# Block-sparse attention and an expert FFN on one core: where the ones matmuls of a weighed step stand in TensorE's order

## The chip, the cores and the metric

The kernel runs on one core of one Trainium2 chip. The metric is the device time of one execution in microseconds; the time of a kernel is the median of several runs. The engines are named as the profile names them: PE (TensorE, matmuls), PEld (TensorE's weight loads, which have their own row in the profile), DVE (VectorE), ACT (ScalarE), POOL (GpSimd) and SP (SyncE, which issues DMAs).

## The reference, cut to what matters

Two blocks, each with a residual and a layer norm around it. The change stands in the attention part of the first one.

```python
# x: [2, 2048, 1024]; 32 query heads of 32, 8 key/value heads (4 query heads share one)
q, k, v = split(layernorm(x) @ w_qkv.T + b_qkv);  q, k = rope(q), rope(k)
scores = einsum('bqhd,bkhd->bhqk', q, k) / 32
scores = where(causal block-sparse mask, scores, min)   # local 16 blocks of 64, every 8th block beyond
probs = softmax(scores);  ctx = einsum('bhqk,bkhd->bqhd', probs, v)
x = x + layernorm(ctx @ w_dense.T + b_dense)
x = x + layernorm(ffn(layernorm(x)))    # base matmul + LoRA of 8 experts, top 2
```

The softmax needs, for each query and head, the maximum of the scores, the exponents, their product with v, and **their sum** over the keys. The sum is what the ones matmuls serve.

## The kernel before, in words

The kernel has three stages: the projections (`project`, up to about 620 us), the attention (`attend`, to about 2260 us) and the output projection with the FFN (`finish`). All that follows is in `attend`.

**Units and steps.** A unit is 512 queries of one batch and one group of four heads; there are 64 (`UNITS`), four for each of the 16 pairs of batch and group. I call the four units of a pair a period, and number them 0 to 3 as the program does (`w % UPB`). A unit is a list of steps (`slots`, made from the table `PLAN` by `phases_of`): a step takes one or two tiles of 128 keys against up to 512 queries, for all four heads. Units 0, 1, 2 and 3 have 3, 7, 9 and 10 steps, 464 in all.

**What a step does.** PE makes its scores, transposed, one matmul (or two, one per key tile) for each head into one of three PSUM banks `ps_s` (L1379); ACT takes the exponents of each head into one of four buffers `probs` (L1297); POOL zeroes what the mask takes away, where needed (L1206, L1211); PE multiplies by v into `ps_o`, four heads side by side, each in 32 columns of the array (`weigh_v`, L1399). The sum over keys is made in one of three ways, by the step's role in `PLAN`: the first two steps are `TAKEN` (POOL adds them into `total`, L1224), `POOLED` steps are added to `total` by POOL (L1238), and `WEIGHED` steps are summed by PE: a matmul of `probs` with a 32-column matrix of ones into `ps_sum`, again four heads side by side (`sum_slot`, L1408). Units 1, 2 and 3 have 2, 3 and 4 `WEIGHED` steps. Each one but unit 3's last is followed by a `POOLED` step of the same unit. At each unit's second step `sum_total` does the same for the previous unit's `total`.

**The maxima of later units.** Between the scores PE also makes the plain scores of units further on ("chunks", `chunk_matmuls`, L142, L149, L151) into a ring of three PSUM banks `ps_m` (two of them are called `ps_d` in the profile), from which DVE takes maxima (L228, L235, L239). When a unit's chunks are through, DVE forms `neg_max` (L250), PE transposes it (`turn_row`, L1366), ACT copies it to `max_row` (L1262), and a DMA puts it under the queries as a further row. `place_maxima` sets which chunks and rows stand in which step, from estimated times.

**PE's order**, written out in the loop at L1450. Iteration k first transposes a row if there is one, then interleaves the four heads' scores of step k+1 with the chunks, and then does the products of step k. I call the latter the burst of step k: the v matmuls, and for a `WEIGHED` step the ones matmuls right behind them:

```python
                mm = weigh_v(k)
                if slots[k][2] == WEIGHED:
                    mm = sum_slot(k)
                if w > 0 and k == phase0[w] + 1:
                    mm = sum_total(w - 1)
                mm.then_inc(weighed, 1)
```

`ahead` says whether a chunk stands before or after each head's scores. The semaphore `weighed` counts steps whose products are done; ACT waits for it at L1291 before it overwrites the `probs` buffer of four steps earlier, and at L1267 and L1274 before it copies `ps_o` and `ps_sum` out. In the last unit, pieces of the output projection (`context.dense`, L874) stand where the chunks would.

Of the kernel before, what the change touches and what calls it, by code (L numbers as in the profile page):

```python
# [120 lines left out]
UNITS = BATCH * GROUPS * UPB  # L121
# [770 lines left out]
def place_maxima(phases):  # L892

    times, first_at = [], []
    for w in range(UNITS):
        first_at.append(len(times))
        times += [phase_time(pieces) for pieces, _ in phases[w % UPB]]
    began = [0.0, *itertools.accumulate(times)]
    cost = [[chunk_time(w % UPB, *c) for c in CHUNKS[w % UPB]] for w in range(UNITS)]
    done = [0, *itertools.accumulate(sum(costs) for costs in cost)]  # L900
    led = sum(cost[w][c] for what, w, c in LEAD if what == "chunk")
    due = [(0.0, led), (began[2] - 0.01, done[2])]
    due += [(began[first_at[w] - 3] - 0.01, done[w + 1]) for w in range(2, UNITS)]

    hull = []
    for point in due:
        while hull and point[0] <= hull[-1][0]:
            hull.pop()
        while len(hull) > 1 and ((hull[-1][1] - hull[-2][1]) * (point[0] - hull[-2][0])
                                 <= (point[1] - hull[-2][1]) * (hull[-1][0] - hull[-2][0])):  # L910
            hull.pop()
        hull.append(point)
    at = lambda c: next(a[0] + (b[0] - a[0]) * (c - a[1]) / (b[1] - a[1])
                        for a, b in zip(hull, hull[1:]) if c <= b[1] + 1e-6)

    slots, k = [[] for _ in times], 0
    for w in range(UNITS):
        total = done[w]
        for c, costs in enumerate(cost[w]):
            total += costs  # L920
            if ("chunk", w, c) in LEAD:
                continue
            time = at(total)
            while k + 1 < len(times) and began[k + 1] <= time:
                k += 1
            slots[k].append(("chunk", w, c))
        if ("row", w, 0) not in LEAD:
            slots[k + 1].insert(0, ("row", w, 0))
    return slots, first_at


TAKEN, POOLED, WEIGHED = "first of the sum", "added by GpSimd", "summed by TensorE"
# [31 lines left out]
def attend(nc, ident, q_hi, q_lo, k_hi, k_lo, v_in, o_out, sum_out, w_dense, w_all, wd, wa, context, lead,  # L964
# [6 lines left out]
    items_in, phase0 = place_maxima(PHASES)  # L971
# [3 lines left out]
    slots = [(w, *PHASES[w % UPB][k - phase0[w]]) for k, w in enumerate(unit_of)]  # L975

    def keys_of(piece, role):

        key, start, mid, end, at = piece
        return slice(P // 2 if mid == start and role == WEIGHED else 0, P)  # L980
# [23 lines left out]
    with ExitStack() as ctx:  # L1004
# [31 lines left out]
        weighed = sem("weighed")  # L1036
# [41 lines left out]
        def _(sp):  # L1078
# [9 lines left out]
            def stage_weights(j):  # L1088

                src, dst, _, _, _ = job_parts(j)  # L1090
                if j > 0:
                    sp.wait_ge(w_low, j)
                sp.dma_start(dst, src).then_inc(w_staged, 16)

            def keep_split(j):
                _, _, _, _, kept = job_parts(j)
                sp.wait_ge(w_low, j + 1)
                if kept:
                    for k in range(2):
                        sp.dma_start(kept[k].bitcast(F32), wa_sb[k][:].bitcast(F32)).then_inc(wa_stored, 16)  # L1100
# [250 lines left out]
        def _(pe):  # L1351
# [31 lines left out]
            def weigh_v(gs):  # L1383


                w, pieces, role = slots[gs]
                if fix0[gs + 1] > fix0[gs]:
                    pe.wait_ge(fix_done, fix0[gs + 1])
                if gs == phase0[w]:
                    if w % UPB == 0:  # L1390
                        pe.wait_ge(lead.v_in[w // UPB % 2], (w // UPB // 2 + 1) * 16)
                    if w > 0:
                        pe.wait_ge(o_done, w)
                pe.wait_ge(exp_done, (gs + 1) * QPG)
                for piece in pieces:
                    key, start, mid, end, at = piece
                    keys = keys_of(piece, role)
                    for h in range(QPG):
                        mm = pe.matmul(ps_o[h * HD:(h + 1) * HD, start:end], v_sb[w // UPB % 2][keys, key, :],  # L1399
                                       probs[gs % 4][keys, h, at:at + end - start], start=(gs == phase0[w]),  # L1400
                                       stop=(gs + 1 == phase0[w + 1] and piece is pieces[-1]),
                                       skip_group_check=True, tile_position=(keys.start, h * HD))
                return mm

            def weigh_ones(source, keys, start, end, at, first, last):

                for h in range(QPG):
                    mm = pe.matmul(ps_sum[h * HD:(h + 1) * HD, start:end], ones[keys],  # L1408
                                   source[keys, h, at:at + end - start],
                                   start=first, stop=last, skip_group_check=True,  # L1410
                                   tile_position=(keys.start, h * HD))
                return mm

            summed = [False] * UNITS

            def sum_slot(gs):
                w, pieces, role = slots[gs]
                for piece in pieces:
                    _, start, _, end, at = piece
                    if not summed[w] and w > 0:  # L1420
                        pe.wait_ge(sum_done, w)
                    mm = weigh_ones(probs[gs % 4], keys_of(piece, role), start, end, at, not summed[w], False)
                    assert summed[w] or (start, end) == (0, TG)
                    summed[w] = True
                return mm

            def sum_total(w):
                pe.wait_ge(added, added_by[phase0[w + 1] - 1])
                if not summed[w] and w > 0:
                    pe.wait_ge(sum_done, w)  # L1430
                return weigh_ones(total[w % 2], slice(0, P), 0, TG, 0, not summed[w], True)

            def maxima(some):
                for what, w, c in some:
                    if what == "row":
                        turn_row(w)
                    else:
                        chunk(w, c)

            def burst(k):  # L1440

                _, pieces, role = slots[k]
                return sum(end - start for _, start, _, end, _ in pieces) * (2 if role == WEIGHED else 1)
# [6 lines left out]
            for k, w in enumerate(unit_of):  # L1450
                tiles = [(k + 1, h) for h in range(QPG if k + 1 < NPH else 0)]
                rows = [item for item in items_in[k] if item[0] == "row"]
                some = items_in[k][len(rows):]
                if k == phase0[1]:
                    pe.wait_ge(ones_set, 2)
                maxima(rows)
                fill_at = k - phase0[UNITS - 1] - DENSE_FROM
                fill = [0] * (QPG + 1)
                if fill_at >= 0:
                    share = NPH - phase0[UNITS - 1] - DENSE_FROM  # L1460
                    fill = [DENSE * (fill_at * QPG + n) // (share * QPG) for n in range(QPG + 1)]
                if fill_at == 0:
                    pe.wait_ge(reduced, CHUNK0[-1])
                    pe.wait_ge(row_done, UNITS)
                done = 0
                ahead = not rows and (k == 0 or burst(k - 1) >= 2 * TG)
                for n, (gs, h) in enumerate(tiles):
                    if ahead:
                        upto = n * len(some) // len(tiles) + 1
                        maxima(some[done:upto])  # L1470
                    scores(gs, h)
                    if not ahead:
                        upto = (n + 1) * len(some) // len(tiles)
                        maxima(some[done:upto])
                    done = upto
                    if fill[n + 1] > fill[n]:
                        context.dense(pe, 0, 0, fill[n], fill[n + 1])
                maxima(some[done:])
                if not tiles:
                    context.dense(pe, 0, 0, fill[0], fill[QPG])  # L1480
                mm = weigh_v(k)
                if slots[k][2] == WEIGHED:
                    mm = sum_slot(k)
                if w > 0 and k == phase0[w] + 1:
                    mm = sum_total(w - 1)
                mm.then_inc(weighed, 1)
            sum_total(UNITS - 1).then_inc(weighed, 2)
            pe.wait_ge(context.ident_in, 16)
# [427 lines left out]
```

## Time and profile before

| | us |
|---|---|
| median of 3 runs | 3116.89 |
| lowest, highest run | 3116.46, 3119.44 |
| the profiled execution | 3118.96 |
| its span | 3117.3 |
| PE busy in the span | 3046.2 (98%) |
| DVE, POOL, ACT busy | 2030.2 (65%), 1720.1 (55%), 1332.5 (43%) |

In a timeline row the first two numbers are the start and the length in us; then come engine, line, operation, output<-input, shapes, and the count of instructions merged into the row. In brackets at its end stands the idle time of that engine ahead of it and what ended it. A matmul of this kernel on plain float32 data in 32 columns leaves two records, so that the four of a burst read x8. Two matmuls overlap in the array, so what one costs is read from the distance of its start to the next start, not from its length.

### The profile page before, as it was taken

How to read it: one execution, taken by the hardware profiler on the slowest of the kernel's cores; microseconds unless marked ns; L12 is line 12 of the kernel's file. 1: busy time of each engine (PE TensorE's matmuls, PEld its weight loads, DVE VectorE, ACT ScalarE, POOL GpSimd, SP SyncE). 2: the span in 40 equal slices, each digit the busy share in tenths (PEclk: the TensorE clock that was granted, in tenths of full speed). 3: DMA queues.
4: the chain of work that ended last, by engine and by line, in shares of the span. 5: the costliest groups of instructions: out<-in, count | busy, mean ns of one | idle time of the engine just before them, and what ended most of it. 6: DMA issues, size and time to landing. Idle time of an engine off the chain costs nothing. (4 is left out here: it accounts for less than half of the span.)

```text
span 3117.3 us, 51111 instructions
## 1 busy us (share of the span) xinstructions
PE 3046.2 (98%) x18752; PEld 2170.1 (70%) x18752; DVE 2030.2 (65%) x4935; ACT 1332.5 (43%) x2535; POOL 1720.1 (55%) x1042
## 2 busy tenths in 40 slices
PE   6999999999999999999999999999989999999997
PEld 5888888755555555555555555555589999999997
DVE  7767776676666666666666666676256655555554
ACT  3222222256666666666666666666511111111111
POOL 2222222268888887888888888888722222222221
PEclk9999999999999999999999999999999999999998
DMA  5333333413213222232212321322253333222321
GB/s 178 120 119 115 127 122 107 132 43 92 59 39 80 69 72 54 57 78 73 64 46 63 92 59 46 79 66 68 75 160 85 85 81 82 82 81 82 81 82 41
DMA packets 214042, 259.94 MB, mean 83 GB/s; under 512 B 48160, under 2 KB 131616, under 8 KB 213792
## 3 DMA queue, kind: packets, MB, share of 16 engines
q1 hardware_dynamic: 213792, 256.68, 29.0%
q8 instruction: 149, 2.44, 0.3%
q14 instruction: 101, 0.83, 0.1%
HBM read 165.85 MB, written 90.24 MB: 82 GB/s over the span
## 5 line engine op out<-in xcount | busy, mean ns | idle before, releaser
L1297 ACT ACTIVATE probs<-ps_s 128x512 f32<-128x512 f32 (+2 forms) x1856 | 946.9, 577 | 507.6 <-PE ps_s L1379 473.0
L1238 POOL TENSOR_TENSOR total<-total,probs 128x2048 f32<-128x2048 f32 (+6 forms) x288 | 811.3, 2817 | 27.5 <-POOL total L1238 2.8
L1379 PE MATMUL ps_s<-qp,kp 97*128 97x512 f32 (+3 forms) x2368 | 760.7, 365 | 4.4 <-DMA qp<-max_row 2.1
L1379 PEld LDWEIGHTS ps_s<-qp,kp 97*128 97x128 f32 x2368 | 428.1, 191 | 283.4 <-ACT probs L1297 145.4
L235 DVE CUSTOM_DVE_ANT_0 masked<-ps_d,mask_diag 128x512 bf16<-128x512 f32 (+3 forms) x667 | 422.0, 638 | 171.4 <-PE ps_d L142 170.7
L1399 PE MATMUL ps_o<-probs,v_a 128*32 128x512 f32 (+7 forms) x4736 | 474.9, 493 | 8.0 <-POOL probs L1206 6.4
L142 PE MATMUL ps_d<-kp,qp 96*128 96x512 f32 (+3 forms) x1178 | 461.7, 395 | 1.9
L239 DVE TENSOR_REDUCE part_max<-ps_d 128x1 f32<-128x512 f32 (+2 forms) x511 | 318.8, 624 | 153.7 <-PE ps_d L142 151.3
L1593 POOL TENSOR_TENSOR single<-single 128x1 f32<-128x1 f32 x96 | 53.0, 552 | 549.9 <-DVE single L1676 549.9
L497 POOL TENSOR_TENSOR swapped<-swapped,cos_sin 128x512 f32<-128x512 f32 x80 | 126.9, 1586 | 352.8 <-DVE swapped L601 352.8
L1206 POOL TENSOR_SCALAR_AFFINE_SELECT probs<-probs 128x512 f32<-128x512 f32 x256 | 161.5, 637 | 233.6 <-ACT probs L1297 233.6
L1224 POOL TENSOR_TENSOR total<-probs 128x1536 f32<-128x1536 f32 (+1 forms) x64 | 275.7, 4308 | 23.8 <-ACT probs L1297 19.0
L142 PEld LDWEIGHTS ps_d<-kp,qp 96*128 96x128 f32 x1178 | 223.9, 191 | 80.3 <-DVE part_max L235 35.1
L235 DVE CUSTOM_DVE_ANT_0 masked<-ps_m,mask_diag 128x512 bf16<-128x512 f32 (+3 forms) x335 | 213.7, 638 | 88.9 <-PE ps_m L142 87.2
L693 PE MATMUL ps_qk<-xt_hi,wqk_hi 128*128 128x512 f32 x640 | 256.8, 401 | 2.3 <-DVE xt_lo L565 2.1
L693 PE MATMUL ps_qk<-xt_hi,wqk_lo 128*128 128x512 f32 x640 | 254.1, 397 | 0.0
L693 PE MATMUL ps_qk<-xt_lo,wqk_hi 128*128 128x512 f32 x640 | 253.4, 396 | 0.0
L142 PE MATMUL ps_m<-kp,qp 96*128 96x512 f32 (+3 forms) x586 | 231.3, 395 | 0.7
L541 ACT ACTIVATE raw<-ps_qk,bqk 128x512 f32<-128x512 f32 x80 | 55.0, 688 | 382.6 <-PE ps_qk L693 375.7
L1399 PEld LDWEIGHTS ps_o<-probs,v_a 128*32 128x32 f32 (+1 forms) x4736 | 105.5, 108 | 158.7 <-issue 59.4
L239 DVE TENSOR_REDUCE part_max<-ps_m 128x1 f32<-128x512 f32 (+3 forms) x251 | 156.3, 623 | 71.9 <-PE ps_m L142 70.8
L874 PE MATMUL ps_d<-wd_hi,ctx_lo 128*128 128x512 f32 x512 | 203.1, 397 | 0.0
(158 smaller groups left out, 5318.9 us busy)
## 6 DMA issues: line engine op xcount, KB each, us to landing
qp<-q_hi SPq DMA_DIRECT2D x128, 256.0 KB, 3.9
xin<-x_dram SPq DMA_DIRECT2D x32, 512.0 KB, 4.1
q_hi<-hi SPq DMA_DIRECT2D x64, 256.0 KB, 2.0
q_lo<-lo SPq DMA_DIRECT2D x64, 256.0 KB, 2.3
qp<-q_lo SPq DMA_DIRECT2D x64, 256.0 KB, 4.5
o_all<-o_sb SPq DMA_DIRECT2D x64, 256.0 KB, 2.7
ctx_t<-o_all SPq DMA_DIRECT2D x32, 512.0 KB, 6.4
inv<-inv_sums SPq DMA_DIRECT2D x128, 128.0 KB, 6.1
```

The costliest lines, as they stand in the source:

```text
L142: return pe.matmul(bank[:, 0:width], query(h), k[0:3 * HD, start:start + width], start=True, stop=True)
L235: dve.tensor_tensor_reduce(self.masked[c // n_seg % 2][:, 0:width], bank[:, 0:width], self.mask_diag[:, 512 - width:512], 1.0, NEG, ALU.ad ...
L239: dve.reduce_max(part_max[:, h * TPG + tl, seg:seg + 1], bank[:, 0:segments[seg][1]], AX.X).then_inc(self.reduced, 1)
L497: pool.tensor_tensor(swapped[r % 2][:], swapped[r % 2][:], cos_sin[j][:, 1, :], ALU.mult).then_inc(sin_done, 1)
L693: mm = pe.matmul(ps_qk[(j * QK_TILES + r) % 4][:], w[:, k, r * P:(r + 1) * P], x_t[j][:, k, :], start=(k == 0 and part == 0), stop=(k == K ...
L874: mm = pe.matmul(bank, parts[x_part][:, k, :], weights[w_part][:, k, cols], start=(j == 0), stop=(last and j == 3 * KC - 1))
L1206: pool.affine_select(out=p, in_=p, compare_op=ALU.is_ge, fill=0.0, base=0, pattern=[[0, QPG], [1, P]], channel_multiplier=-1).then_inc(fix ...
L1224: pool.tensor_tensor(into[:, :, start:TG], probs[gs % 4][:, :, start:TG], probs[(gs + 1) % 4][:, :, start:TG], ALU.add).then_inc(added, 1)
L1238: pool.tensor_tensor(into, into, probs[gs % 4][:, :, at:at + end - start], ALU.add).then_inc(added, 1)
L1297: act.activation(probs[gs % 4][:, h, cols], ps_s[tile % 3][:, cols], ACT.Exp).then_inc(exp_done, 1)
L1379: mm = pe.matmul(ps_s[tile % 3][:, at:at + end - start], kp[w // UPB % 2][0:3 * HD + 1, key * P:(key + 1) * P], qp[w % 4][0:3 * HD + 1, h, ...
L1399: mm = pe.matmul(ps_o[h * HD:(h + 1) * HD, start:end], v_sb[w // UPB % 2][keys, key, :], probs[gs % 4][keys, h, at:at + end - start], star ...
```

## The change

The ones matmuls of a `WEIGHED` step leave its burst. They are put on the list `late` and issued in the next iteration, after the second of its four heads' scores (and the chunks that stand with them). Only a `WEIGHED` step that is its unit's last keeps them in the burst. `sum_total` stays where it is. The step's count on `weighed` comes with the ones matmuls.

```diff
-            summed = [False] * UNITS
+            summed, late = [False] * UNITS, []
...
                         upto = (n + 1) * len(some) // len(tiles)
                         maxima(some[done:upto])
                     done = upto
+                    if n == 1 and late:
+                        sum_slot(late.pop()).then_inc(weighed, 1)
                     if fill[n + 1] > fill[n]:
                         context.dense(pe, 0, 0, fill[n], fill[n + 1])
                 maxima(some[done:])
                 if not tiles:
                     context.dense(pe, 0, 0, fill[0], fill[QPG])
+                if late:
+                    sum_slot(late.pop()).then_inc(weighed, 1)
                 mm = weigh_v(k)
+                if w > 0 and k == phase0[w] + 1:
+                    mm = sum_total(w - 1)
+                if slots[k][2] == WEIGHED and k + 1 < phase0[w + 1]:
+                    late.append(k)
+                    continue
                 if slots[k][2] == WEIGHED:
                     mm = sum_slot(k)
-                if w > 0 and k == phase0[w] + 1:
-                    mm = sum_total(w - 1)
                 mm.then_inc(weighed, 1)
```

Only PE's order changes. Here it is at two places. The first is PE in a unit 3, from the burst of its step 3 (`WEIGHED`) to that of step 4; `ps_o` is the v product, `ps_sum` the ones product, `ps_s` the scores, `ps_d`/`ps_m` with `kp,qp` the chunks. Before:

```order
L1399 MATMUL ps_o<-probs,v_a 32x512 x4
L1408 MATMUL ps_sum<-probs,ones 32x512 x4
L142 MATMUL ps_d<-kp,qp 128x384
L1379 MATMUL ps_s<-qp,kp 128x512
L142 MATMUL ps_d<-kp,qp 128x512
L1379 MATMUL ps_s<-qp,kp 128x512
L142 MATMUL ps_m<-kp,qp 128x384
L1379 MATMUL ps_s<-qp,kp 128x512
L142 MATMUL ps_d<-kp,qp 128x512
L1379 MATMUL ps_s<-qp,kp 128x512
L142 MATMUL ps_d<-kp,qp 128x384
L1399 MATMUL ps_o<-probs,v_a 32x512 x4
```

And with the change:

```order
L1399 MATMUL ps_o<-probs,v_a 32x512 x4
L142 MATMUL ps_d<-kp,qp 128x384
L1379 MATMUL ps_s<-qp,kp 128x512
L142 MATMUL ps_d<-kp,qp 128x512
L1379 MATMUL ps_s<-qp,kp 128x512
L1408 MATMUL ps_sum<-probs,ones 32x512 x4
L142 MATMUL ps_m<-kp,qp 128x384
L1379 MATMUL ps_s<-qp,kp 128x512
L142 MATMUL ps_d<-kp,qp 128x512
L1379 MATMUL ps_s<-qp,kp 128x512
L142 MATMUL ps_d<-kp,qp 128x384
L1399 MATMUL ps_o<-probs,v_a 32x512 x4
```

The four ones matmuls moved behind two chunks and two heads' scores; nothing else moved.

The second is PE in a unit 2, after the burst of step 5 (`WEIGHED`), where the next iteration begins with a row transpose (L1366). Before:

```order
L1399 MATMUL ps_o<-probs,v_a 32x512 x4
L1408 MATMUL ps_sum<-probs,ones 32x512 x4
L1366 MATMUL ps_d<-ident_lead,neg_max 16x128
L1379 MATMUL ps_s<-qp,kp 128x256
L1379 MATMUL ps_s<-qp,kp 128x192
L142 MATMUL ps_d<-kp,qp 128x128
L1379 MATMUL ps_s<-qp,kp 128x256
L1379 MATMUL ps_s<-qp,kp 128x192
L142 MATMUL ps_m<-kp,qp 128x128
L142 MATMUL ps_d<-kp,qp 128x128
```

And with the change:

```order
L1399 MATMUL ps_o<-probs,v_a 32x512 x4
L1366 MATMUL ps_d<-ident_lead,neg_max 16x128
L1379 MATMUL ps_s<-qp,kp 128x256
L1379 MATMUL ps_s<-qp,kp 128x192
L142 MATMUL ps_d<-kp,qp 128x128
L1379 MATMUL ps_s<-qp,kp 128x256
L1379 MATMUL ps_s<-qp,kp 128x192
L142 MATMUL ps_m<-kp,qp 128x128
L142 MATMUL ps_d<-kp,qp 128x128
L1408 MATMUL ps_sum<-probs,ones 32x512 x4
```

Here the transpose stands right behind the v matmuls, and the ones matmuls nine instructions later.

## Rows read from the trace of the kernel before

**Rows 1.** The page: the span, and the busy time of each engine.
```profile
span 3117.3 us, 51111 instructions
PE 3046.2 (98%) x18752; PEld 2170.1 (70%) x18752; DVE 2030.2 (65%) x4935; ACT 1332.5 (43%) x2535; POOL 1720.1 (55%) x1042
```
**Rows 2.** Busy time in a stretch: PE, PEld, DVE, ACT, POOL, PEclk, DMA, GB/s.
```profile
1000.00:1400.00 400.00, 397.61 (x2810) 222.78 (x2801) 275.12 (x743) 253.19 (x514) 332.82 (x193) 1.00 0.26 66
```
**Rows 3.** Timeline of PE, a unit 3, steps 2 and 3: start, length.
```profile
1519.39 1.06 PE L1399 MATMUL ps_o<-probs,v_a 128*32 128x512 f32 x8
1520.38 0.50 PE L1379 MATMUL ps_s<-qp,kp 97*128 97x512 f32 x1
1520.72 0.28 PE L142 MATMUL ps_m<-kp,qp 96*128 96x256 f32 x1
1520.84 0.39 PE L1379 MATMUL ps_s<-qp,kp 97*128 97x512 f32 x1
1521.07 0.40 PE L142 MATMUL ps_d<-kp,qp 96*128 96x512 f32 x1
1521.31 0.40 PE L1379 MATMUL ps_s<-qp,kp 97*128 97x512 f32 x1
...
1521.99 0.39 PE L142 MATMUL ps_m<-kp,qp 96*128 96x512 f32 x1
1522.31 1.06 PE L1399 MATMUL ps_o<-probs,v_a 128*32 128x512 f32 x8
1523.19 1.04 PE L1408 MATMUL ps_sum<-probs,ones 128*32 128x512 f32 x8
1524.16 0.44 PE L142 MATMUL ps_d<-kp,qp 96*128 96x384 f32 x1
1524.44 0.40 PE L1379 MATMUL ps_s<-qp,kp 97*128 97x512 f32 x1
```
**Rows 4.** Timeline of PE and PEld in a unit 2: weight loads around bursts.
```profile
1192.57 0.30 PEld L1379 LDWEIGHTS ps_s<-qp,kp 97*128 97x128 f32 x2 [0.84 <-ACT probs L1297]
1192.57 0.47 PE L1379 MATMUL ps_s<-qp,kp 97*128 97x384 f32 x2
...
1195.51 0.13 PEld L1408 LDWEIGHTS ps_sum<-probs,ones 128*32 128x32 f32 x4 [0.30 <-issue]
1195.93 1.04 PE L1408 MATMUL ps_sum<-probs,ones 128*32 128x512 f32 x8
```
**Rows 5.** Timeline of the same place: the burst of step 5, neg_max, the transpose.
```profile
1195.05 1.06 PE L1399 MATMUL ps_o<-probs,v_a 128*32 128x512 f32 x8
...
1196.08 0.22 DVE L250 TENSOR_REDUCE neg_max<-part_max 128x16 f32<-128x64 f32 x1
...
1196.90 0.28 PE L1366 MATMUL ps_d<-ident_lead,neg_max 128*16 128x128 f32 x1
```
**Rows 6.** Waits of PEld, 620 to 2200 us: total us, times, longest.
```profile
PEld ps_s L1379 <- ACT probs L1297: 134.7, 214, 0.8
...
PEld ps_d L142 <- DVE part_max L235: 34.7, 78, 0.8
```
**Rows 7.** Timeline of PE in a unit 1 (step 4) and a unit 2 (step 6).
```profile
1166.91 0.49 PE L1379 MATMUL ps_s<-qp,kp 97*128 97x512 f32 x1
...
1167.24 0.39 PE L142 MATMUL ps_d<-kp,qp 96*128 96x512 f32 x1
...
1198.02 0.28 PE L142 MATMUL ps_d<-kp,qp 96*128 96x128 f32 x1
...
1198.20 0.38 PE L142 MATMUL ps_m<-kp,qp 96*128 96x256 f32 x1
...
1198.42 0.37 PE L1379 MATMUL ps_s<-qp,kp 97*128 97x256 f32 x2
```
**Rows 8.** The chain that ended last, between attention and FFN.
```profile
2265.64 4.71 SPq L864
...
2274.45 16.02 DMA wa_lo<-wa_kept_lo
```

## The prediction

> **What bounds the kernel now.** I began with the page: PE is busy 98% of the span and no other engine over 65% [rows 1]. That is an average over three stages, so next I took the busy time by stretches in the attention, where the change stands. In a typical 400 us of it PE is busy 397.6 us at full granted clock (2.4 GHz), POOL 333, DVE 275, ACT 253 [rows 2]. The reader is to see that PE bounds this stage by throughput: there are some 2 us in 400 without a matmul in flight. Whether the "busy" time is well used, however, the busy share does not tell, since matmuls overlap. For that I read the distances between starts in the timeline [rows 3, 4].
>
> Three distances matter there. Inside a run of scores and chunks a 512-column matmul costs 0.24 us (1521.07 to 1521.31), a 256-column one 0.12 (1520.72 to 1520.84). A burst of four v matmuls costs 0.99 us until the next scores start (1519.39 to 1520.38). With ones matmuls behind them the v part costs 0.88 (1522.31 to 1523.19) and the ones part 0.97 (to 1524.16), 1.85 together. So in the burst the ones matmuls add only 1.85 - 0.99 = **0.86 us**.
>
> The edges of a burst cost too. The last chunk ahead of one takes 0.32 us (1521.99 to 1522.31) where 0.24 is usual: 0.08 to get in. The first scores behind one take 0.34 (1520.38 to 1520.72), again 0.10 too much; the 384-column chunk at 1524.16 takes 0.28, by the same measure about 0.10 over the 0.18 of its columns. And the last pass in a burst is longer than the others, which is inside the 0.99.
>
> Why, is seen at the weight loads [rows 4]. Inside a burst the load of the ones begins at 1195.51, 0.42 us before the matmul it serves, behind the running one. The load of the first scores after a burst begins at 1192.57, together with its matmul, after 0.84 us without any load. The full-width loads are not drawn ahead over a burst of 32-column matmuls. The Trainium skill has two rules that pull in different directions here. One says that TensorE has a reorder window of 64 instructions that "pulls LDWEIGHTS ahead of in-flight MATMULs" (TensorE: Matmul & The Clock Gate, the table at its top). By it alone the edges would cost nothing and the move would be free. The other says that a change of the tiling mode, as against a change of tile, drains the engine (TensorEngine Tiling (Array Packing), Key Properties); the 0.84 us without a load side with that one.
>
> **The change, part by part.**
>
> *What moves.* In each period of four units 2 + 3 + 3 = 8 bursts lose their ones matmuls (unit 3's fourth `WEIGHED` step is its last and keeps them), so 8 x 16 = 128 moves, of four or (one in eight, two pieces of together 448 columns) eight matmuls. No engine gets an instruction more or less, no DMA moves, and SP's and POOL's queues are as they were.
>
> *The ones matmuls as a burst of their own.* They leave a place where they cost 0.86 us. They now stand between a chunk or scores and another one, so they cost what a lone burst of the same form does: 0.99, plus 0.08 to get in, plus 0.10 on the first matmul behind it: 1.17. The v matmuls' burst keeps its own two edges. Difference: 1.17 - 0.86 = 0.31, read to two digits; I take **0.32 us** a move, since the ordinary 512-column distance is rather 0.235 than 0.24 (1520.84 to 1521.07 is 0.23). 128 x 0.32 = **+41 us**. For the two-piece moves I take the same as an estimate, since only the edges count. All of it is on the path, because PE has no idle time to put it in [rows 2], and the work after the attention follows it: the chain goes through SP's issue of the FFN's weights and their 16 us transfer, which begin only when the attention is over [rows 8].
>
> *A new wait: the row transpose behind a short burst.* In unit 2, step 5, DVE finishes `neg_max` at 1196.08 + 0.22 = 1196.30, and PE comes to the transpose at 1196.90 [rows 5]. Without the ones matmuls it comes at 1195.05 + 0.99 = 1196.04, and has to wait until about 1196.35: 0.3 us, with all of PE's queue behind it. Once a period: 16 x 0.3 = **+5 us**. The two other rows that follow a `WEIGHED` burst have their `neg_max` earlier. Bounds: 0 (if PE's own lateness grows by then) and 0.4.
>
> *Waits that may go.* In the middle of an iteration ACT and DVE now get about a microsecond in which PE makes nothing for them. What is there to gain? PEld waited for ACT 214 times, 134.7 us in sum, and for DVE's L235 34.7 us [rows 6]. But most of the long ones are the 0.84 us behind bursts, as in rows 4, whose releaser is only the semaphore that came last. What costs PE is seen in its distances. In unit 1, step 4, the scores at 1166.91 take 0.33 instead of 0.24, since they waited for a free bank; in unit 2, step 6, a 128-column chunk takes 0.18 (1198.02 to 1198.20) and a 256-column one 0.22 instead of 0.12 (to 1198.42), waiting for DVE [rows 7]. The ones matmuls will stand near both, and I let them take away 0.1 and 0.2 us there, and 0.1 at others like them: 0.4 us a period, **-6 us**. Bounds: nothing, and about 0.6 us a period (10 us) if every such wait next to a moved burst goes.
>
> *The count on `weighed` comes later.* Step k's count arrives in the middle of iteration k+1. ACT wants it before the exponents of step k+4, whose scores are made in iteration k+3; more than one iteration (about 3 us) is left. The copies of `ps_o` and `ps_sum` wait for counts of a unit's last step or later, which did not move. The ones matmuls' own wait for `sum_done`, the copy of the previous sum, now comes later and so is easier. Cost nothing; the cover is that iteration.
>
> *Sum*: 41 + 5 - 6 = **+40 us**. Against the profiled execution (3118.96) that is 3159; the median of the runs before, 3116.89, is 2 us below it, so for the median I forecast **3157 us**.
>
> **The rivals.**
>
> *Faster: the middle feeds ACT and DVE, and a change of mode is covered.* The mechanism is at the places of rows 7: scores and chunks come in two short runs rather than one, so the three banks of each ring are never full and PE's loads are never late. For it: the burst of 1.85 us leaves ACT and DVE idle. Against it: the edges of 0.08 and 0.10 us are at every burst I read, long and short, with a wait around or without. It decides if the edges together cost less than the waits return, which by the bound of 0.6 us in 8 moves is 0.08 us a move. With free edges and all the waits gone the time is 3117 - 10 = 3107. By the reorder window the Trainium skill would have this one; that sentence is all its weight. Chance 0.08, half of it for the full price and half for a time within 6 us of the kernel before, where part of the edges stays.
>
> *Half cost.* Part of the 0.32 is hidden, because PE at the moved place would have waited for a bank anyway, or the lone ones burst is entered with its weights loaded. The entry and the first full matmul behind (0.18) could go, and the longer last pass (0.13) stay: 128 x 0.14 = 18 us, less the 6 of waits: 3117 + 12 = 3129; with only half of the edges gone 3141. Chance 0.13 for something between 3125 and 3141.
>
> *Dearer: the interruption breaks more.* The chunks and scores behind the moved burst start late together, and DVE, with four chunks in one iteration of 3 us, falls behind at the following short burst. Another 0.15 us a move would be 19 us: 3176. For it: DVE and PE nearly balance in the short iterations. Against it: a period's DVE work is 275 of 400 us [rows 2], and each moved burst gives it a pause. Chance 0.08.
>
> *It does not do what it says*: some of the 128 stay in the burst. The order of the built kernel shows them moved, so I give that nothing.
>
> **How the numbers follow.** My own case has 0.71; its range is 3145 to 3168, from the bounds of the small terms (0 to 6, 0 to 10) and 0.02 us either way on each move. The range that should hold the time 8 times in 10 takes in the upper part of the half-cost case and the near part of the dearer one: 3136 to 3172. About 0.2% (6 us) is what a measurement of this kernel can tell from no change. Faster by more than that: 0.04, one half of the first rival. Within it: 0.04, the other half. Slower: 0.92, from the three others.
>
> **What would show it.** In the profile of the changed kernel: a start distance of about 0.99 us from the moved ones to the next full-width matmul, 0.32 for the 512-column matmul ahead, 0.34 for the one behind; the v burst of a `WEIGHED` step at 0.99 instead of 0.88 + 0.97. The transpose of unit 2's step 6 preceded by a wait for `neg_max`. The attention longer by all 40 us, project and finish unchanged. I am wrong if the matmul behind the moved burst starts within 0.9 us, or if a period, four units from burst to burst, does not grow by some 2.5 us.

## The result, and the profile after

| | before | changed |
|---|---|---|
| median, us | 3118.16 | 3159.57 |
| lowest, highest run | 3116.46, 3119.53 | 3157.93, 3162.92 |
| span of the profiled execution | 3117.3 | 3156.8 |

The changed kernel is slower: 1.0132 times the time of before, 95% interval 1.012 to 1.0144. That is 41 us.

The page of the changed kernel, its first lines, against [rows 1]:

```profile
span 3156.8 us, 51111 instructions
PE 3077.2 (97%) x18752; PEld 2145.8 (68%) x18752; DVE 2039.3 (65%) x4935; ACT 1344.7 (43%) x2535; POOL 1719.4 (54%) x1042
```

The instructions are as many as before on every engine. Between the first v burst and the last the attention grew by 41.8 us in the profiled executions (1637.2 to 1679.0); the stages ahead of it and behind it took no more than before. The same 400 us stretch as in [rows 2] (columns: PE, PEld, DVE, ACT, POOL busy, PEclk, DMA, GB/s):

```profile
1000.00:1400.00 400.00, 396.65 (x2762) 213.67 (x2761) 270.33 (x738) 250.31 (x503) 323.22 (x193) 1.00 0.26 66
```

PE is as busy as before (396.65 against 397.61) at the same full clock, and gets 2762 matmul records done where it did 2810. This is the point to learn from: most of the loss is not in idle time. It is in the distances. Here is PE's timeline at the place of [rows 3], a unit 3, from the v matmuls of step 3 (start, length, then the instruction):

```profile
1544.20 0.39 PE L142 MATMUL ps_m<-kp,qp 96*128 96x512 f32 x1
1544.52 1.07 PE L1399 MATMUL ps_o<-probs,v_a 128*32 128x512 f32 x8
1545.51 0.45 PE L142 MATMUL ps_d<-kp,qp 96*128 96x384 f32 x1
1545.79 0.40 PE L1379 MATMUL ps_s<-qp,kp 97*128 97x512 f32 x1
1546.03 0.40 PE L142 MATMUL ps_d<-kp,qp 96*128 96x512 f32 x1
1546.27 0.39 PE L1379 MATMUL ps_s<-qp,kp 97*128 97x512 f32 x1
1546.59 1.07 PE L1408 MATMUL ps_sum<-probs,ones 128*32 128x512 f32 x8
1547.58 0.45 PE L142 MATMUL ps_m<-kp,qp 96*128 96x384 f32 x1
1547.87 0.40 PE L1379 MATMUL ps_s<-qp,kp 97*128 97x512 f32 x1
...
1548.57 0.34 PE L142 MATMUL ps_d<-kp,qp 96*128 96x384 f32 x1
1548.84 0.64 PE L1399 MATMUL ps_o<-probs,v_a 128*32 128x512 f32 x4
```

The v matmuls take 0.99 us to the next full-width one, the ones matmuls again 0.99 (1546.59 to 1547.58). The scores ahead of the ones take 0.32 (1546.27 to 1546.59) and the 384-column chunk behind them 0.29. From burst to burst it is 1548.84 - 1544.52 = 4.32 us, against a mean of 4.00 for this step before (table below). Each piece has the size that a lone burst had before.

The second place, the transpose after unit 2's step 5, timeline of PE, PEld and DVE, against [rows 5]:

```profile
1208.43 1.06 PE L1399 MATMUL ps_o<-probs,v_a 128*32 128x512 f32 x8
...
1209.46 0.22 DVE L250 TENSOR_REDUCE neg_max<-part_max 128x16 f32<-128x64 f32 x1
1209.74 0.09 PEld L1366 LDWEIGHTS ps_d<-ident_lead,neg_max 128*16 128x16 f32 x1 [1.15 <-DVE neg_max L250]
1209.74 0.28 PE L1366 MATMUL ps_d<-ident_lead,neg_max 128*16 128x128 f32 x1 [0.24 <-DVE neg_max L250]
```

PE reaches the transpose at about 1209.42 (1208.43 + 0.99) and stands until 1209.74, with nothing in flight for 0.24 us. The list of PE's own waits in the attention (us in total, times, longest) has two lines for `neg_max` that the kernel before had not among its waits, one for each name of the bank that the transpose writes:

```profile
PE ps_o L1399 <- POOL probs L1206: 6.3, 30, 0.5
PE ps_d L1366 <- DVE neg_max L250: 3.5, 11, 0.6
PE ps_s L1379 <- DMA qp<-max_row: 2.1, 1, 2.1
PE ps_m L1366 <- DVE neg_max L250: 2.0, 6, 0.8
```

To see where a whole period grew, I took the starts of the v bursts from both traces and formed, for each step, the mean distance to the next step's v burst over 14 of the 16 periods (all but the first and the last). The ones matmuls that are moved out of a step's burst stay within this distance, so it grows by what the move costs:

```
step (unit, index)    before   changed   difference
1,3                   3.797    4.032     +0.235
1,5                   3.765    4.033     +0.268
2,3                   3.915    4.266     +0.351
2,5                   3.958    4.559     +0.600
2,6                   2.824    2.782     -0.042
2,7                   3.659    3.985     +0.327
3,3                   4.000    4.323     +0.322
3,5                   4.187    4.491     +0.304
3,7                   4.048    4.361     +0.313
the 20 others                            within 0.010
a period              101.09   103.77    +2.68
```

The eight steps that lost their ones matmuls grew, one of them by twice as much, and no other did. 16 x 2.68 = 43 us; the measured difference is 41, and the last period grew by 1.6 us only.

### The profile page after: what moved, and what is told of

The parts are those of the page before. It is cut to its first block and busy times, and to the rows that moved or that the text cites. A ratio compares the mean times of both kernels' runs of the same rounds, so it can differ in the third digit from the quotient of the medians.

```text
span 3156.8 us, 51111 instructions
## 1 busy us (share of the span) xinstructions
PE 3077.2 (97%) x18752; PEld 2145.8 (68%) x18752; DVE 2039.3 (65%) x4935; ACT 1344.7 (43%) x2535; POOL 1719.4 (54%) x1042
## 5 line engine op out<-in xcount | busy, mean ns | idle before, releaser
L1297 ACT ACTIVATE probs<-ps_s 128x512 f32<-128x512 f32 (+2 forms) x1856 | 959.0, 575 | 571.5 <-PE ps_s L1379 532.5
L874 PE MATMUL ps_d<-wd_hi,ctx_hi 128*128 128x512 f32 x512 | 199.8, 390 | 2.5 <-PEq L1004 2.5
```

The source lines that it names most:

```text
L874: mm = pe.matmul(bank, parts[x_part][:, k, :], weights[w_part][:, k, cols], start=(j == 0), stop=(last and j == 3 * KC - 1))
L1297: act.activation(probs[gs % 4][:, h, cols], ps_s[tile % 3][:, cols], ACT.Exp).then_inc(exp_done, 1)
```

## The experiments

Seven ask what the cost belongs to, three whether it can be turned round. Differences in a step are from the same table as above, made for each kernel. Each kernel was measured together with the kernel before, whose median was 3117.10 to 3118.24 us in these series; the ratios are to it. By an edge pair I mean what a burst costs on its way in and out together, the 0.32 us of the prediction.

**e1: late, but in the next step's burst.** The block in the middle is taken out, so that the late ones matmuls are issued right ahead of the next step's v matmuls:

```diff
-                    if n == 1 and late:
-                        sum_slot(late.pop()).then_inc(weighed, 1)
```

> The moved ones matmuls are issued at the end of the next iteration, right ahead of that step's v matmuls, so they are late by a whole step but share a burst with them. Edge theory (each burst of 32-column matmuls costs about 0.32 us of edges, and nothing else in the move costs): the number of bursts is that of the kernel before, so the time is 3118 within 6 us, and the period of four units is 101.1 us. Rival (the delay itself costs, through the probs buffers or through the bursts' uneven lengths): slower than before by 10 us or more. Rival (relief of ACT and DVE matters): below 3112. The wait of the row transpose after unit 2's step 5 should stay in part, since the burst of step 5 is short here too: up to 5 us.

Measured 3129.17 us, ratio to before 1.0035 (1.0021 to 1.0049). So three quarters of the 41 us are gone though the ones matmuls come even later than in the changed kernel: lateness by itself is not most of the cost. But it is 11 us over before: more than I allowed the edge theory, and by its number in the band of the rival, that the delay costs. The trace has steps 2,5 at +0.389 and 3,7 at +0.133, two of the three `WEIGHED` steps of a period that stand ahead of a transpose; the others nearly cancel with the steps behind them. A period is 101.55 us against 101.09. PE's waits for `neg_max` are there again:

```profile
PE ps_d L1366 <- DVE neg_max L250: 3.6, 11, 0.6
...
PE ps_m L1366 <- DVE neg_max L250: 2.1, 6, 0.8
```

**e9b: as e1, without the steps ahead of a transpose** (1,3, 2,5 and 3,7).

```diff
-                if slots[k][2] == WEIGHED and k + 1 < phase0[w + 1]:
+                if slots[k][2] == WEIGHED and k + 1 < phase0[w + 1] and "row" not in [item[0] for item in items_in[k + 1]]:
```

> As e1 (ones matmuls late, but in the next step's burst), except that steps ahead of a row transpose keep theirs, 80 of the 128 moved. If e1's 11 us were the transpose's wait alone: the time of the kernel before, 3118 within 4 us, and no step's distance off by over 0.05 us except in pairs that cancel. Rival (lateness itself costs): over 3122.

Measured 3119.47 us, ratio 1.0008 (0.9999 to 1.0016); the period is 101.05 us against 101.09. With as many bursts as before and no transpose behind a shortened one the move costs nothing that can be measured, and gains nothing either. The ones matmuls are late and still four narrow ones here, so neither the delay nor their number makes the 0.32 us. (e9, the same experiment with a condition that fails where a step has no chunk, gave no result.)

**e2: only unit 3's steps are moved.**

```diff
-                if slots[k][2] == WEIGHED and k + 1 < phase0[w + 1]:
+                if slots[k][2] == WEIGHED and k + 1 < phase0[w + 1] and w % UPB == 3:
```

> Only unit 3's three WEIGHED steps are moved (48 of the 128). Edge theory: 48 x 0.32 = 15 us over the kernel before, 3133. Rival (a cost once per unit or period, or one that grows with all moves together): not in proportion, 3118 to 3125 or over 3140.

Measured 3132.09 us, ratio 1.0047 (1.0035 to 1.006): 14 to 15 us for 48 moves, 0.3 each. The steps 3,3, 3,5 and 3,7 grew by 0.314, 0.303 and 0.320, all others by no more than 0.012. The cost goes with the number of moves: 48 of them make 14 to 15 us, 128 make 41.

**e3: all but unit 2's step 5.**

```diff
-                if slots[k][2] == WEIGHED and k + 1 < phase0[w + 1]:
+                if slots[k][2] == WEIGHED and k + 1 < phase0[w + 1] and (w % UPB, k - phase0[w]) != (2, 5):
```

> Unit 2's step 5 keeps its ones matmuls in the burst, the other 112 moves stay. Theory with the wait for neg_max: 16 x (0.32 + 0.28) = 10 us faster than the changed kernel, 3150; the step's distance from burst to burst falls by 0.6 us. Rival (no wait behind the transpose, all steps cost alike): 16 x 0.32 = 5 us faster, 3155.

Measured 3149.43 us, ratio 1.0104 (1.0091 to 1.0118), 10 us under the changed kernel; the step is back at +0.002. PE's waits for `neg_max` fall from 5.5 us in 17 times to 1.0 in 2, both in the first period:

```profile
PE ps_m L1366 <- DVE neg_max L250: 0.7, 1, 0.7
PE ps_d L1366 <- DVE neg_max L250: 0.3, 1, 0.3
```

**e5 and e6: the same work without a change of the array's form.** In place of the four 32-column ones matmuls of each tile stands one matmul over the full array, in the middle (e5) or in the burst (e6). Both leave out the sums of heads 1 to 3 in `WEIGHED` steps and add head 0's instead, over all 128 keys of a tile.

```diff
+                if wide:
+                    return pe.matmul(ps_sum[:, start:end], ones_wide[:], source[:, 0, at:at + end - start],
+                                     start=first, stop=last, skip_group_check=True)
```

and for e6 `if False:` in place of the condition for `late.append(k)`.

> In place of the four 32-column ones matmuls of a WEIGHED step stands one full-width matmul of head 0's probabilities with a 128 x 128 matrix of ones, in float32 as before, in the middle of the next iteration as in the changed kernel. What is left out: the sums of heads 1 to 3 (and of head 0's upper half of keys nothing is taken away) in WEIGHED steps. Theory (the edges come with the change between four 32-column tiles and the full array): no edges at the moved place; the matmul costs its streaming time of 0.86 us, and the time is that of the same matmul in the burst (e6) within 6 us, both near 3118. Rival (any break in the run of scores and chunks, or the change between the number formats of scores and ones, makes the edges): e5 is 35 to 45 us slower than e6.

> The same full-width ones matmul in the burst, right behind the v matmuls, as in the kernel before; it leaves out the same sums. Both theories: near the kernel before (3118), since the array changes its form once on the way in and once on the way out in either case, and the one matmul streams as long as the four did. It is the base for e5.

Measured: e5 3122.15 us, ratio 1.0007 (0.9998 to 1.0017); e6 3123.86 us, ratio 1.0016 (1.0007 to 1.0025). So e5 is not slower than its base e6, where the rival had it 35 to 45 us slower. Standing in the middle costs nothing once the matmul uses the full array, although its data are plain float32 between scores and chunks of the type float32r, as those of the narrow ones are (the profile prints f32 for both). The timeline of e5 (PE, the same place of a unit 3) shows it:

```profile
1524.22 0.39 PE L1380 MATMUL ps_s<-qp,kp 97*128 97x512 f32 x1
1524.45 1.02 PE L1409 MATMUL ps_sum<-probs,ones_wide 128*128 128x512 f32 x2
1524.91 0.74 PE L142 MATMUL ps_m<-kp,qp 96*128 96x384 f32 x1
1525.49 0.40 PE L1380 MATMUL ps_s<-qp,kp 97*128 97x512 f32 x1
```

The scores ahead take the ordinary 0.23 (0.32 in the changed kernel). From the start of the ones to the second matmul behind them it is 1.04 us, of which the 384-column chunk is 0.18, so the ones cost 0.86: the price that they had inside a burst. In the changed kernel the same stretch is 1547.87 - 1546.59 = 1.28. 0.09 + 0.24 = 0.33 a move. In e5 step 2,5 is still 0.318 longer, about the wait for `neg_max` by itself. The few us that e6 has over before stand in the three steps with a transpose behind the ones matmul (1,3, 2,5 and 3,7: +0.100, +0.096, +0.085).

**e4: the totals move too.** The ones matmuls of the previous unit's `total` leave step 1's burst as well:

```diff
                 mm = weigh_v(k)
                 if w > 0 and k == phase0[w] + 1:
-                    mm = sum_total(w - 1)
+                    late.append(k)
+                    continue
```

> The changed kernel, and the ones matmuls of the 63 previous units' totals leave the burst of step 1 and stand in the middle of the next iteration too. Edge theory: 63 x 0.32 = 20 us more than the changed kernel, 3180; the first of the new distances is 0.3 us longer in units 0 to 3 alike. Rival (the cost belongs to the WEIGHED steps, to their probs buffers or to where POOL stands): no more than 5 us.

Measured 3175.01 us, ratio 1.0181 (1.0167 to 1.0195): 15 us over the changed kernel, not 20. The rival is out, since these are no `WEIGHED` steps. But the steps did not pay alike: against before, 1,1 has +0.328, 2,1 +0.317, 3,1 +0.117, and 0,1 nothing (-0.014). At both exceptions PE had been late for another reason before. In unit 0 the burst that follows had waited for POOL's masking. Here is its first matmul and the chunk ahead of it in the kernel before, and then in e4:

```profile
1452.44 0.39 PE L142 MATMUL ps_d<-kp,qp 96*128 96x512 f32 x1
1453.05 0.42 PE L1399 MATMUL ps_o<-probs,v_a 128*32 128x256 f32 x4 [0.21 <-POOL probs L1206]
...
1479.27 0.40 PE L142 MATMUL ps_d<-kp,qp 96*128 96x512 f32 x1
1479.60 0.64 PE L1399 MATMUL ps_o<-probs,v_a 128*32 128x256 f32 x8
```

The distance fell from 0.61 to 0.33 us, and this paid for the edges. In unit 3 it was no wait for POOL: the last two chunks of the step took 0.65 us up to the burst (1518.74 to 1519.39), of which the ordinary distances and the edge make 0.44, and 0.45 in e4 (1547.97 to 1548.42). PE's waits in the attention of e4, where the changed kernel had 6.3 us in 30 times:

```profile
PE ps_o L1399 <- POOL probs L1206: 2.8, 16, 0.2
```

The 15 times that are gone are those of unit 0; the others are at unit 1's first step and stay. So an edge is hidden, in whole or in part, where PE was late for another reason.

**e7: fewer bursts.** If an edge pair costs 0.32 us, the kernel before has 464 of them, one for each burst. Here a step's burst is held back by an iteration and issued with the next one's:

```diff
+            def hold(k):
+                last = phase0[unit_of[k] + 1] - 1
+                return (last - k) % 2 == 1 and not any(item[0] == "row" for item in items_in[k + 1])
...
-                mm = weigh_v(k)
-                if slots[k][2] == WEIGHED:
-                    mm = sum_slot(k)
-                if w > 0 and k == phase0[w] + 1:
-                    mm = sum_total(w - 1)
-                mm.then_inc(weighed, 1)
+                if hold(k):
+                    held.append(k)
+                    continue
+                for kk in (*held, k):
+                    mm = weigh_v(kk)
+                    if slots[kk][2] == WEIGHED:
+                        mm = sum_slot(kk)
+                    if w > 0 and kk == phase0[w] + 1:
+                        mm = sum_total(w - 1)
+                    mm.then_inc(weighed, 1)
+                held.clear()
```

> The kernel before, with bursts put together: a step's v and ones matmuls are held back by one iteration and issued in one burst with the next step's, where the two are of one unit and no row transpose stands between them. That is 10 steps a period, 160 in all. Edge theory: each burst saved gives back what a move cost, 160 x 0.32 = 51 us, less waits in the longer run of scores and chunks: eight chunks at DVE's 0.61 us against eight scores and chunks in 3.8 us, with three banks in the ring, so little; 3068, and anything from 3060 to 3085 speaks for it. Rival (edges are cheap when the run is long, or the rings of three banks make PE wait as long as is saved): 3110 or more.

Measured 3102.77 us, ratio 0.9952 (0.9939 to 0.9966): 15 us faster than before, so it beats both kernels, and far short of the 51. Step by step the pair 2,7 and 2,8 gives back its full 0.32 us a period, the pair 1,5 and 1,6 0.24, unit 3's four pairs 0.31 together, and the pairs 0,1 and 0,2, 1,1 and 1,2, and unit 2's first two (together) nothing. That is 0.87 us a period, 14 us. The weight loads at the end of such a run say why (PEld, timeline of e7; in brackets the idle time ahead and its releaser):

```profile
1181.50 0.19 PEld L1379 LDWEIGHTS ps_s<-qp,kp 97*128 97x128 f32 x1
1181.95 0.19 PEld L142 LDWEIGHTS ps_d<-kp,qp 96*128 96x128 f32 x1 [0.27 <-DVE part_max L235]
1182.06 0.19 PEld L1379 LDWEIGHTS ps_s<-qp,kp 97*128 97x128 f32 x1
1182.56 0.19 PEld L142 LDWEIGHTS ps_m<-kp,qp 96*128 96x128 f32 x1 [0.30 <-DVE part_max L239]
```

Towards the end of eight scores and eight chunks without a burst the ring of three banks is full, and the last chunks go at DVE's pace. My expectation had counted the three banks as enough slack; they are not.

**e8: also across a transpose**, `return (last - k) % 2 == 1`.

> As e7, also where a row transpose stands between the two steps: 13 steps a period, 208 in all. Edge theory alone: 3118 - 67 = 3051. With the wait for neg_max (the transpose then follows the last chunk at once, with nothing of PE's between): three times a period 1 us or more is lost, 48 us, so slower than e7 by 15 to 35 us. Rival (no such wait): 15 us faster than e7.

Measured 3176.27 us, ratio 1.0187 (1.0173 to 1.0201), 74 us slower than e7 and not 15 to 35. PE waited for `neg_max` 33 times:

```profile
PE ps_d L1366 <- DVE neg_max L250: 17.9, 22, 1.6
...
PE ps_m L1366 <- DVE neg_max L250: 9.0, 11, 1.5
```

That is 27 us of standing: after the first period not three waits each but two, one of 1.2 to 1.6 us at the transpose between 2,5 and 2,6 and one of 0.2 at that between 1,3 and 1,4. A second effect came with it that I had not thought of: the granted clock. In the same 400 us it was 0.97, where before and e7 have 1.00:

```profile
1000.00:1400.00 400.00, 390.71 (x2719) 222.33 (x2719) 262.61 (x730) 245.72 (x500) 321.32 (x190) 0.97 0.24 61
```

The lower clock comes right after the long wait. Here is such a place: the transpose, and two stretches around it (columns as in [rows 2]):

```profile
1116.48 0.28 PE L1366 MATMUL ps_m<-ident_lead,neg_max 128*16 128x128 f32 x1 [1.28 <-DVE neg_max L250]
...
1115.00:1119.00 4.00, 2.72 (x18) 2.50 (x17) 2.80 (x15) 2.22 (x6) 3.38 (x3) 0.83 0.01 4
1119.00:1123.00 4.00, 4.00 (x36) 1.41 (x35) 0.78 (x4) 0.32 (x1) 2.76 (x4) 0.74 0.00 0
```

The v part of the next burst takes 1.71 us there (1119.14 to 1120.85), where that of the burst ahead of the wait took 0.88 (1109.99 to 1110.87). In e8 the granted clock is 0.95 from 620 to 1000 us and 0.97 from 1000 to 2200, in e7 0.97 and 1.00. As an estimate, PE loses 0.02 x 380 + 0.03 x 1200 = 44 us by that, which is more than the 27 us of standing. What the 48 further saved bursts give back and what the chunks of the longer runs wait for I did not split. It fits that of the 4.2 us by which a period of e8 is longer than one of e7, 3.6 stand at the pair 2,5 and 2,6.

**e10: the other pairing**, `return k < last and (last - k) % 2 == 0 and not any(...)`, the rest as in e7.

> As e7, but the pairs of each unit begin one step earlier or later: unit 0 holds step 0, unit 1 steps 0, 2, 4, unit 2 steps 0, 2, 4, 6, unit 3 steps 1, 3, 5; 11 a period, 176 in all. In e7 a saved burst gave back its 0.3 us only where the step had fewer or smaller chunks, and about nothing where eight full chunks stand in a row. If that is DVE's pace with three banks, this pairing does about as e7 does, 3098 to 3112. If pairs with the unit's first step are worse (its chunks are full ones everywhere), 3112 to 3125. Edge theory without rings: 3118 - 56 = 3062.

Measured 3119.32 us, ratio 1.0005 (0.9996 to 1.0014), in the second of the expected bands, that of the reason that pairs with a unit's first step are the worse ones: 177 saved bursts (one more than I had counted), and nothing won. Which pairs are put together decides, not how many. The reason is not borne out by the steps. Against before, from the end of one burst to the end of the next, the pairs with a first step give -0.01 (0,0 and 0,1, with the step behind them), -0.19 (1,0 and 1,1) and +0.10 us (2,0 and 2,1). What eats the gain are the pair 1,2 and 1,3 with +0.27 and unit 3's three pairs with +0.26, +0.25 and +0.19; the pairs 2,4 and 2,5 and 2,6 and 2,7 give back 0.21 and 0.33. What PE waits for in the losing pairs stays open.

## Why the prediction was right

It said 3157 us, with 3145 to 3168 for its own case; 3159.57 was measured, 41 us over before where it had summed up 40.

*What bounds the kernel.* PE by throughput, with next to no idle time to hide an edge in: seven steps paid between 0.235 and 0.351 us each, and e2 a proportional share; from the other side it is shown by e4, where the edges vanished at one step and shrank at another, both of which had slack.

*The edges, 0.32 us a move, +41 us.* Seven steps grew by 0.235 to 0.351, the eighth by about 0.32 after its wait; e2 gives 0.3 a move, and the changed kernel against e5 0.33 at one place. That they come from the change between 32-column tiles and the full array is what the runs show together: e5 and e6 rule out any interruption and the number format, e9b the delay and the four matmuls as such. The drain that the Trainium skill states for a change of the tiling mode (TensorEngine Tiling (Array Packing), Key Properties) agrees with e5. By the reorder window of the Trainium skill alone (TensorE: Matmul & The Clock Gate, the table at its top), as the prediction took it, the changed kernel would have had the time of before; it was 41 us above. The part of the cost that is the drain, and the part that is the weights' load behind it, these runs don't separate.

*The new wait, +5 us.* In its place and of its size: 5.5 us in 17 waits, of which 15 stand at unit 2's step 5, mostly 0.24 or 0.28 us each, and are gone in e3; step 2,5 has 0.28 over an edge pair, and in e5 the wait stands alone.

*Waits that may go, -6 us.* This term was too large. What the steps show below 8 x 0.32 + 0.28 = 2.84 us a period is 0.16 us, so under 3 us in all: 0.08 and 0.05 at steps 1,3 and 1,5, and 0.04 at 2,6. Against it 2,3 grew by 0.03 more than an edge pair. The 0.1 us in unit 1, step 4, came about, as the 0.08 at 1,3. The 0.2 us in unit 2 did not, and this is the part that the prediction had wrong: the two chunks at 1198.02 to 1198.42 (0.40 us) do take only 0.25 now (1212.00 to 1212.25), but the last two chunks ahead of the next burst take 0.49 (1212.46 to 1212.95) where they took 0.38 (1198.63 to 1199.01), so DVE's pace shows again a few matmuls later. Sized by the steps, the sum of +40 would have been some 3 us higher; that the measured 41 is only 1 us above it is in part luck.

*The count on `weighed`.* No wait of ACT on it showed, and in e9b, where five counts a period come a whole iteration late, a period takes what it did before.

*The rivals.* Faster, and half cost, are out: the edges were paid in the changed kernel, in full at six of the eight steps, and with 0.235 and 0.268 us at the two others. The half-cost mechanism is real, but only at places that this change did not touch (e4). The dearer case is out too: no step behind a moved burst grew. Two slips in the prediction's sums changed nothing in this: its 3129 for half cost leaves out the 5 us of the new wait, which make it 3134, and its own bounds end at 3167 rather than 3168.

One reading of e1 stays open in part. Its median is 11 us over before, and its steps account for some 7. The execution that the trace shows took 3123.03 us, 5 over before, and was the shortest of five; what the others, with 3127.5 to 3129.44, spent more is in no trace.

## What to carry to other kernels

When an engine is busy all the time, look at distances between starts before you look for waits: here a burst of narrow tiles costs 0.3 us more than its matmuls, and moving the ones matmuls out of it costs that again each time, with four matmuls of 512 columns (+0.30 to +0.35 where nothing waited) as with eight of together 448 a head (+0.327). Work on narrow tiles belongs together; ask how many changes of the array's form a step has, and whether two steps can share one (e7, 15 us), until a ring of buffers or a dependent transpose becomes the wait. And when you shorten what stands ahead of an instruction, see what that instruction needs: the burst of ones had covered the last reduction of DVE.

## What the runs showed that I had not expected

In e8 a standing of PE of 1.2 to 1.6 us once a period was followed each time by a lower granted clock for some us: 0.97 of full speed from 1000 to 1400 us, where the other kernels have 1.00. The waits of 0.2 us in e8 and of 0.24 to 0.6 at unit 2's step 5 in the changed kernel were not. So a long wait there cost more than its own length; that the wait is the cause is argued from this order of things and not tested by itself. And a float32 matmul over the full array, set among matmuls of the other format, cost its 0.86 us and nothing at its edges (e5).
